# Attention over 9216 positions: a fourth PSUM slot at the start, and three first groups of two tiles

**Profiler page.** How to read it: one execution, slowest core, us unless ns; L and a number is a source line. 1 busy time by engine, 2 the same in 40 slices (tenths; PEclk the granted TensorE clock), 3 DMA queues, 4 the chain that set the end, 5 groups by cost and what they waited for, 6 DMA issues and landing times.

```text
span 2281.8 us, 50224 instructions
## 1 busy us (share of the span) xinstructions
PE 2268.0 (99%) x21992; PEld 1276.8 (56%) x21992; DVE 1913.5 (84%) x2171; ACT 1486.0 (65%) x2643; POOL 239.3 (10%) x196
## 2 busy tenths in 40 slices
PE   8999999999999999999999999999999999999999
PEld 2455555555555555555455555555555555555554
DVE  7888888888888888889888888888888888888886
ACT  6666666666666666666666666666666666666663
POOL 0100010001100010000100011000100011000100
PEclk9999999999999999999999999999999999999999
DMA  2000000000000000001120000000000000000001
GB/s 59 6 6 12 6 7 6 7 12 7 7 7 12 7 6 6 7 16 43 48 48 7 11 7 7 7 12 7 6 7 7 11 7 6 6 12 7 3 3 43
DMA packets 22203, 29.13 MB, mean 13 GB/s; under 512 B 4384, under 2 KB 16608, under 8 KB 21984
## 3 DMA queue, kind: packets, MB, share of 16 engines
q1 hardware_dynamic: 21360, 24.61, 4.1%
q10 hardware_dynamic: 624, 1.31, 0.2%
HBM read 16.56 MB, written 4.72 MB: 9 GB/s over the span
## 4 chain that ended last, share of the span: by engine, by line
PE 98%; DVE 1%; ACT 1%; DMA 0%; issue 0%; SPq 0%; DVEq 0%
PE ring L299 48%; PE zbank L308 48%; PE ring L308 1%; DVE neg_max L581 1%; ACT probs L475 1%; PE ring L381 0%; DMA raw<-x 0%; PE ring L371 0%; DVE bn L614 0%; PE ring L347 0%; DVE acc L573 0%; PE ring L390 0%; PE ring L396 0%; PE zbank L404 0%; SPq L199 0%
## 5 line engine op out<-in xcount | busy, mean ns | idle before, releaser
L475 ACT ACTIVATE probs<-ring,neg_max 128x1024 f32<-128x1024 f32 x1296 | 1434.0, 1111 | 749.2 <-DVE neg_max L581 749.2
L581 DVE TENSOR_REDUCE neg_max<-ring 128x1 f32<-128x1024 f32 x1296 | 1510.5, 1218 | 73.5 <-PE ring L299 72.4
L299 PE MATMUL ring<-raw,y 64*64 64x512 f32 x10368 | 1237.2, 590 | 5.9 <-ACT probs L475 5.2
L308 PE MATMUL zbank<-probs,v_scaled 64*64 64x512 f32 x10128 | 1220.4, 589 | 0.0
L299 PEld LDWEIGHTS ring<-raw,y 64*64 64x64 f32 x10368 | 621.6, 133 | 502.8 <-issue 430.2
L308 PEld LDWEIGHTS zbank<-probs,v_scaled 64*64 64x64 f32 x10128 | 612.7, 133 | 449.7 <-issue 449.5
L576 DVE TENSOR_TENSOR acc<-zbank,acc 128x512 f32<-128x512 f32 x395 | 273.2, 692 | 224.8 <-PE zbank L308 222.6
L681 POOL TENSOR_TENSOR v_scaled<-v,factor 128x192 f32<-128x192 f32 x144 | 161.9, 1152 | 1991.9 <-DVE factor L606 1991.9
L475 ACT ACTIVATION_READ_ACCUMULATOR probs<-ring,neg_max 128x1 f32 x1296 | 252.4, 195 | 0.0
L662 POOL TENSOR_SCALAR x_group<-x_group,mean,rstd 128x384 f32<-128x384 f32 x47 | 77.5, 1648 | 22.0 <-DVE rstd L526 22.0
L547 DVE TENSOR_SCALAR y<-ring,made_weights,rstd 128x192 f32<-128x192 f32 x47 | 22.4, 478 | 19.1 <-PE ring L381 19.1
(11 more groups left out here) (55 smaller groups left out, 104.9 us busy)
## 6 DMA issues: line engine op xcount, KB each, us to landing
x_group<-x SPq DMA_DIRECT2D x94, 96.0 KB, 2.5
out<-acc SPq DMA_DIRECT2D x36, 128.0 KB, 2.4
y<-y SPq DMA_DIRECT2D x94, 48.0 KB, 1.9
raw<-x SPq DMA_DIRECT2D x21, 128.0 KB, 2.6
stage<-x SPq DMA_DIRECT2D x18, 128.0 KB, 2.6
raw<-x SPq DMA_DIRECT2D x3, 256.0 KB, 7.0
raw<-x ACTq DMA_DIRECT2D x3, 256.0 KB, 5.1
raw<-x ACTq DMA_DIRECT2D x3, 128.0 KB, 7.6
```

Of the source, the lines that this page charges most:

```text
L299: last = nc.tensor.matmul(ring[half * C:(half + 1) * C, place_in, r * HALF:(r + 1) * HALF], y[rows, t % 2, m0:m0 + C], raw[rows, j, :], st ...
L308: last = nc.tensor.matmul(z_place(c, row)[h * C:(h + 1) * C, :], v_scaled[rows, group % 2, j, b, :], probs[rows, c % SLOTS, b, h * HALF:(h ...
L475: nc.scalar.activation(probs[:, (NCH * t + j) % SLOTS, b, :], ring[:, slot("scores", t, k), :], ACT.Exp, bias=neg_max[:, t % 2, k:k + 1], ...
L581: nc.vector.tensor_reduce(neg_max[:, t % 2, k:k + 1], ring[:, slot("scores", t, k), :], AX.X, ALU.max, negate=True).then_inc(max_taken, 1)
```

**Starting point.**

| what | value |
|---|---|
| time, median of 3 runs | 2283.79 us (2283.62 to 2284.01) |
| the profiled execution: its time, and its span | 2283.56 us, 2281.8 us |
| TensorE (PE) busy | 2268.0 us, 99% |
| VectorE (DVE) busy | 1913.5 us, 84% |
| ScalarE (ACT) busy | 1486.0 us, 65% |
| GpSimd (POOL) busy | 239.3 us, 10% |
| one addition of z to `acc` (L576), mean | 692 ns |
| TensorE's waits for ScalarE's exponential (L299 <- L475) | 5.2 us, 11 times |

**Reference program.**

```python
def conv1x1(x, w, b):
    return jnp.einsum('bchw,oc->bohw', x, w) + b[None, :, None, None]

def _L0_conv_ref(frame, theta_w, theta_b, phi_w, phi_b, W_w, W_b):
    x = conv1x1(frame, theta_w, theta_b).reshape(B, Cc, N).transpose(0, 2, 1)
    y = conv1x1(frame, phi_w, phi_b).reshape(B, Cc, N)
    scores = jnp.einsum('bnc,bcm->bnm', x, y)
    attn = jax.nn.softmax(scores, axis=1)
    z = jnp.einsum('bnm,bmc->bnc', attn, x)
    return conv1x1(z.transpose(0, 2, 1).reshape(B, Cc, H, Wd), W_w, W_b)

# _gn: group norm, 32 groups of 2 channels, eps 1e-5
x = x + _L0_conv_ref(_gn(x), theta_w, theta_b, phi_w, phi_b, W_w, W_b)
```

**Change tried.**

`TILES` gives the number of tiles of each group: in the first image three groups of two tiles and 22 of three, in the second 24 of three. So there are 49 groups. All sizes that were 3 become the group's own. `zbank` becomes the fourth slot of the ring and holds scores until chunk 10. The statistics of the second image are taken one turn earlier, are gathered by DMAs, and are aggregated without TensorE, the arithmetic on VectorE spread over several chunks. The last upper second product of one tile is moved, by two DMAs, to the lower partitions, so that it runs beside the other two; VectorE's lower addition of the last chunk comes after it. The last store is issued in two halves from SyncE and ScalarE. One of the warm-ups of TensorE before the first scores shrinks from 256 columns to 128.

```diff
+TILES = ((2,) * 3 + (3,) * 22, (3,) * 24)
...
-        ring = ctx.enter_context(nc.psum_tensor("ring", [P, RING, CHUNK], F32))
-        zbank = ctx.enter_context(nc.psum_tensor("zbank", [P, 2, HALF], F32))
+        ring = ctx.enter_context(nc.psum_tensor("ring", [P, RING + 1, CHUNK], F32))
+        zbank = ring[:, RING, :].rearrange("p (r n) -> p r n", r=2)
...
-                for b in range(G):
-                    filled.append(("scores", t, G * j + b))
+                if NCH * t + j == LOW_LAG:
+                    four_slots = len(filled)
+                for b in range(tiles[t]):
+                    filled.append(("scores", t, tiles[t] * j + b))
...
+        slot_of, held_before = {}, {}
+        newest = [(i - RING - 1, None) for i in range(RING + 1)]
+        for i, what in enumerate(filled):
+            s = newest.index(min(newest[0:RING + 1 if i < four_slots else RING]))
+            slot_of[what], held_before[what] = s, newest[s][1]
+            newest[s] = i, what
+        zbank_held = newest[RING][1]
...
+            def gather_bn():
+                sp.wait_ge(bn_taken, 2 * NCH)
+                for h in range(2):
+                    for e in range(PER_GROUP):
+                        for k in range(MEMBERS):
+                            sp.dma_start(group_bn[h * C + e:(h + 1) * C:PER_GROUP, k, :],
+                                         bn[k:P:MEMBERS, :, :].rearrange("p j s -> p (j s)")
+                                         ).then_inc(bn_gathered, 16)
...
-                for h in range(2):
+                for h in range(2 if c < LAST else 1):
                     sp.dma_start(out_halves[group // GROUPS, h, :, j, :],
                                  acc[h * C:(h + 1) * C, j, :]).then_inc(out_stored[j], 16)
...
+            sp.dma_start(moved_v, v_scaled[C:P, (TG - 1) % 2, NCH - 1, G - 1, :]).then_inc(moved, 16)
+            sp.dma_start(moved_probs, probs[C:P, LAST % SLOTS, G - 1, :]).then_inc(moved, 16)
...
+            def moved_product():
+
+                for h in range(2):
+                    last = nc.tensor.matmul(z_place(LAST, 0)[h * C:(h + 1) * C, :], moved_v,
+                                            moved_probs[:, h * HALF:(h + 1) * HALF], start=False, stop=True)
+                last.then_inc(moved_done, 1)
...
+                    if low == 0:
+                        pe.wait_ge(probs_made, units_before[zbank_held[1]] + zbank_held[2] + 1)
...
-            make_means(0, 2)
-            warm_up(HALF // 2)
+            make_means(2)
+            warm_up(HALF // 4)
...
-                        for k in range(G * j, G * j + G):
+                        for k in range(tiles[t] * j, tiles[t] * (j + 1)):
                             scores(t, k)
...
-                        if t == SWAP and j == 0:
-                            wait_slot("mean", 1)
-                            pe.wait_ge(half_stat_made, 2)
-                            make_means(1, slot("mean", 1))
...
+            act.wait_ge(added, LAST + 1)
+            act.dma_start(out_halves[B - 1, 1, :, NCH - 1, :], acc[C:P, NCH - 1, :]).then_inc(out_stored[NCH - 1], 16)
...
-                    if t == SWAP and j == 0:
-                        second_moment(1, slot("mean", 1))
-                    if t == SWAP and j == 1:
-                        inverse_root(1, slot("variance", 1))
+                    if t == SWAP - 1 and j == MOMENTS:
+                        aggregate_gathered()
+                    if t == SWAP - 1 and j == GUESS:
+                        guess_root(1, moments[:, 1, 1:2])
```

More of the change, by code:

```diff
@@ L22 @@
 UP_LAG = LOW_LAG + 1
-V_AT, V_STEP, Y_AT, Y_STEP = 192, 192, 256, 256
+V_AT, Y_AT = 192, 256
+V_STEP, Y_STEP = {2: 384, 3: 192}, {2: 384, 3: 256}
 ADD_LAG = UP_LAG + 1
@@ L26 @@
 WARM_UP = 4
+MOMENTS, GUESS, THIRD_ORDER, NEWTON = 2, 3, 4, 6
 RSQRT_GUESS = 0x5F3759DF
@@ L48, in attention_kernel @@
     UNITS = NCH * G
-    GROUPS = N // (P * G)
-    TG = B * GROUPS
+    GROUPS = len(TILES[0])
+    tiles = [n for batch in TILES for n in batch]
+    TG = len(tiles)
     GM = G * P
-    OWN = GM // 2
+    m_before = [P * sum(batch[:i]) for batch in TILES for i in range(len(batch))]
+    units_before = [NCH * sum(tiles[:t]) for t in range(TG + 1)]
+    firsts, lasts = (0, GROUPS), (GROUPS - 1, TG - 1)
+    PER_GROUP = C // NORM_GROUPS
+    MEMBERS = 2 * PER_GROUP
     SWAP = GROUPS - 1
@@ L55, in attention_kernel @@
     TAIL = TG * NCH - LOW_LAG
-    assert C * 2 == P and N % CHUNK == 0 and N % GM == 0 and B == 2
-    assert UNITS % RING == 0
+    assert C * 2 == P and N % CHUNK == 0 and B == 2
+    assert all(P * sum(batch) == N for batch in TILES) and max(tiles) == G
     with ExitStack() as ctx:
@@ L95, in attention_kernel @@
         bn = sb("bn", [P, NCH, 6])
-        half_stat = sb("half_stat", [P, B, 2])
-        mean = sb("mean", [P, B])
+        half_stat = sb("half_stat", [P, 2])
+        group_bn = sb("group_bn", [P, MEMBERS, NCH * 6])
+        moments = sb("moments", [P, B, 2])
         rstd = sb("rstd", [P, B])
-        second = sb("second", [P, B])
+        second = sb("second", [P, 1])
         variance = sb("variance", [P, 1])
@@ L133, in attention_kernel @@
         variance_read = sem("variance_read")
+        bn_gathered = sem("bn_gathered")
+        aggregated = sem("aggregated")
         rstd_made = sem("rstd_made")
@@ L166, in attention_kernel, with own @@
             for j in range(NCH):
-                for b in range(G):
-                    filled.append(("scores", t, G * j + b))
+                if NCH * t + j == LOW_LAG:
+                    four_slots = len(filled)
+                for b in range(tiles[t]):
+                    filled.append(("scores", t, tiles[t] * j + b))
                 if j == PREPARE and t < TG - 1:
                     filled.append(("yv", t + 1))
-                if t == SWAP and j == 0:
-                    filled.append(("mean", 1))
-                if t == SWAP and j == 1:
-                    filled.append(("variance", 1))
-        position = {what: i for i, what in enumerate(filled)}
+        for c in range(TAIL, LAST + 1):
+            filled.append(("z", c))
+        slot_of, held_before = {}, {}
[5 more added lines that the diff above has]
+        zbank_held = newest[RING][1]
         def slot(*what):
-            return position[what] % RING
+            return slot_of[what]
         def place(c):
             return c // NCH, c % NCH
+        def own(t):
+            return C * tiles[t]
         def z_place(c, row):
@@ L187, in z_place @@
                 return zbank[:, c % 2, :]
-            return ring[:, (len(filled) + c - TAIL) % RING, row * HALF:(row + 1) * HALF]
+            return ring[:, slot("z", c), row * HALF:(row + 1) * HALF]
+        moved_probs = raw[0:C, 0:2, :].rearrange("p j n -> p (j n)")
+        moved_v = raw[0:C, 2, 0:C]
         def turns(turn):
@@ L201, in load_group @@
             def load_group(batch, t, parity):
-                m0 = (t - batch * GROUPS) * GM
                 for h in range(2):
-                    sp.dma_start(x_group[h * C:(h + 1) * C, parity, :],
-                                 x[batch, :, bass.ds(m0, GM)]).then_inc(x_group_loaded[parity], 16)
+                    sp.dma_start(x_group[h * C:(h + 1) * C, parity, 0:P * tiles[t]],
+                                 x[batch, :, bass.ds(m_before[t], P * tiles[t])]
+                                 ).then_inc(x_group_loaded[parity], 16)
             sp.dma_start(narrow_sb[:, :], narrow_weights).then_inc(narrow_loaded, 16)
@@ L249, in turn @@
                             copy_y(t + 1)
+                if t == SWAP - 1:
+                    gather_bn()
                 for j in range(NCH):
@@ L252, in turn @@
                         load_raw(j)
-                    if j == PREPARE and t < TG - 1 and t != SWAP - 1:
+                    if j == PREPARE and t < TG - 1 and t != SWAP - 2:
                         copy_y(t + 1)
@@ L268, in wait_slot @@
             def wait_slot(*what):
-                if position[what] < RING:
+                held = held_before[what]
+                if held is None:
                     return
-                held = filled[position[what] - RING]
                 if held[0] == "scores":
-                    pe.wait_ge(probs_made, UNITS * held[1] + held[2] + 1)
+                    pe.wait_ge(probs_made, units_before[held[1]] + held[2] + 1)
+                elif held[0] == "z":
+                    pe.wait_ge(added, held[1] + 1)
                 elif held[0] == "first y":
@@ L294, in scores @@
                         pe.wait_ge(y_copied[t % 2], 32 * ((t + 1) // 2))
+                if t == 0 and k == 1:
+                    pe.wait_ge(yv_read, 2)
                 for r in range(2):
@@ L320, in second_products @@
                         pe.wait_ge(v_made, len(V_PIECES) * group + v_piece_at[at] + 1)
-                    if low >= 2 and t < TG:
+                    if low == 0:
```

(134 more changed lines are left out.)

75 lines of the change are left out of this document (39 added, 36 removed).

**Predicted.** VectorE was taken to bound the scores-only start with four slots, TensorE the rest. Terms -15.0, +9.5, -0.8 and +0.9 us sum to -5.4 us, giving 2278.4 us, range 2276.0 to 2281.2.

**Outcome.** New time over old: 0.9973, so close to no change.

The changed kernel takes 2278.27 us (median of 12 runs, 2276.88 to 2279.49) against 2283.98 us before: ratio 0.9973, interval 0.9966 to 0.998, or 5.7 us less. The profiled execution has a span of 2277.2 us, 4.6 us under that of before.

The account below looks back on a forecast made before the run.

Parts of the forecast that it names:

- short groups: Two-tile chunks at the start: each join of maxima and sums may stall TensorE, charged 0.9 us for three groups.
- first second product earlier: Start of the kernel: with 22 units of scores ahead instead of 33, second products begin 15.0 us earlier.
- eleven units of scores come back: After the start: eleven units of scores are deferred, not removed, and cost 11 x 0.86 = 9.5 us later.
- statistics off TensorE: Statistics of batch 1 (the second image): they move off TensorE, where nothing waited, with no term in the sum.
- end: last call and last store: Kernel end: TensorE's last single-row call loses a tile, the last store uses two queues; 0.8 us gained in all.
- the 2 us at each short group that the prediction feared: Strongest opposing case: VectorE's joins and waits for scaled v eat the gain, ending at 2284.5 us; slower by over 0.2%: 0.05.
- VectorE binds with four slots: Scores before the first second product: the ring no longer binds; VectorE does, at 3.50/3 = 1.17 us a unit.
- the first score starts at 18.0 us: Start of the kernel: first score at 18.0 us, since the warm-up and the first y and v shrink.
- 45.5 us for the first second product: End of the scores-only start: estimated after VectorE's eighteenth max near 41.2 us, joined sums, next max, exponential and a last score.

**Why the prediction was right, and which steps of it were not.**

**The main cause is the start: 22 units of scores instead of 33 run ahead of the first second product, and a fourth slot lets them follow each other at VectorE's pace.** A unit is the scores of one tile of 128 positions against one chunk of 1024. In that stage TensorE waits for exponentials; with second products to do it hardly does. Between the profiles of before and after, the first second product moves from 60.49 to 46.32 us, 14.17 us earlier, and the eleven units deferred cost 11 x 2.575/3 = 9.44 us later: 4.7 us net. The prediction had 15.0 and 9.5, a net of 5.5; the mechanism held.

Runs on another chip, where the kernel before took 2284.65 us, split the change, with the longer warm-up in each. With the change's end and statistics alone, three tiles in each group and three PSUM slots, the kernel took 2281.56 us, with groups of two at the start as well 2279.28, and with the fourth slot too 2277.81. These medians mix executions with and without a fall of TensorE's clock. Of the executions with a mean granted clock of 1.000 the four medians are 2283.82, 2281.67, 2279.27 and, from a single execution, 2277.17 us. So the end and the statistics bring about 2.2 us, the short groups 2.4 after their own cost, and the fourth slot 2.1: the start is two thirds of it.

**That the forecast of 2278.4 us met 2278.27 to 0.13 us is luck.** Two wrong terms nearly cancelled, the short groups, taken 1.7 us too low, and the statistics, taken 1.4 us too high. A fall of the clock that the prediction did not have took about 2 us in six of the twelve executions, and the median lies between those and the rest: at a mean granted clock of 1.000 the changed kernel took 2276.9 us, 1.5 under the forecast. The account of the two profiles, of which the one after has the fall and the one before has not:

| term | predicted, us | measured, us |
|---|---|---|
| first second product earlier | -15.0 | -14.17 |
| eleven units of scores come back | +9.5 | +9.44 |
| short groups | +0.9 | +2.6 (2.3 stalls, 0.35 for y and v of one more group) |
| statistics off TensorE | 0 | -1.39 |
| end: last call and last store | -0.8 | -1.0 (0.86 and 0.14) |
| sum | -5.4 | -4.5 (spans: -4.6) |

The first term holds the loss by the clock, so without the fall it would be nearer -16 us; that is an estimate from the 2.3 us between the executions at 1.000 and at 0.998. The 2.3 us of stalls are what is left of 46.32 to 151.78 us, the starts of the 1st and the 28th second product: 105.46 us, less 27 second products and 16 scores of two tiles at 1.717, 11 scores of three at 2.575 and three makings of y and v at 0.35, which is 103.2.

- *That each join of maxima and sums may stall TensorE in the short groups, as two-tile chunks take TensorE 3.44 us and VectorE 3.03.* Wrong place for most of it, and 0.9 us was too little; the 2 us at each short group that the prediction feared did not come, it is 2.6 us for all three. Where both scores and second products have two tiles, the chain shows 1.72 us after 1.72 us, and only 0.4 us is lost, beside two makings of y and v. The other 1.9 us are lost where scores have gone on to three tiles and second products, ten chunks behind, are still on two: 0.63, 0.44 and 0.83 us, between the second products at 102.33 and 111.54, 124.42 and 133.79, 138.08 and 151.78 us. A chunk there takes 4.30 us of TensorE against 4.19 of VectorE, with joins on top. The sum was made for the pure stage and not for the lag's mixture. With three slots, and the short groups put in the middle of the first image, the kernel took 2284.71 us instead of 2281.56 without any, and showed the same stretch there.
- *That the statistics move off TensorE, where nothing waited, at no gain.* That nothing waited was true and was the wrong question. TensorE is saturated there, so its own work is the path: 1.38 us of matmuls and slower neighbours. The group of that stretch went from 48.09 to 46.70 us, and issuing the three matmuls three times cost the kernel before 1.2 us.
- *That VectorE binds with four slots, at 1.17 us a unit (1.19 in the sum).* Right in kind, 1.10 to 1.13 us in size.
- *That the first score starts at 18.0 us, as the warm-up and the first y and v shrink.* Wrong: 18.89 in the profile. The shorter warm-up could bring nothing, since in the kernel before TensorE waited 0.5 us for VectorE's first weights ahead of the first y and v; these start at 17.34 us before and after. With TensorE's clock at half they then took 1.55 us instead of 1.21. With groups of three and three slots, in a trace with the clock at 1.00, the first score started at 18.68 us. The forecast 45.5 us for the first second product, measured at 46.32, was missed by little because the late first score and the fall work against VectorE's faster pace.
- *The end, 0.8 us.* It gave 1.0: 0.86 between the last scores and the last addition, in line with the tile taken from the single-row call, and 0.14 behind it, where the last store is issued from two queues. The two were not tried apart.

What sets off the fall of the clock near 16 us stays open. The warm-up of 256 columns put back did not remove it, and the start of the kernel before has it too in some executions.

**What to carry to other kernels.**

Where an engine is saturated, look at its own small instructions as well as at waits: three matmuls of one column, and the matmuls beside them, were worth 1.4 us, a quarter of the gain of 5.7. A pipeline whose second stage runs some chunks behind is never all of one size when sizes change; work out the balance for the mixed stretch, here large scores over small second products, and not only for each size by itself. When the sum comes out right, check its terms against the trace one by one. And where the clock differs between executions of one kernel, compare those with the same mean granted clock before reading a difference of 2 us.

**What was unexpected of the hardware.**

The granted clock of TensorE fell to 0.50 in some executions of the same kernel and not in others, at about 16.2 us in the trace of the changed kernel, though TensorE had been busy for all of the two us before, and was back at 1.00 about 7 us later. The times of the changed kernel spread by 2.6 us with it. The kernel before spreads as well: on the chip of the runs that split the change it took 2283.53 to 2284.29 us at a mean granted clock of 1.000 and 2285.88 to 2286.54 at 0.998. So a median depends on how many of its executions have the fall. In the twelve runs of each kernel on which the result rests, the changed kernel was above 2278.7 us in six, and the kernel before above 2286 in one. So 5.7 us rather understates the gain: between executions at 1.000 on one chip, with the longer warm-up put back, it is 2283.82 - 2277.17 = 6.65 us.

With four slots and groups of three, a wait of 1.9 us at the end of the first group came ahead of a second fall, which made ten matmuls take 4.09 us instead of 2.13. TensorE was busy for 1.69 of the 4 us before it; with three slots it was busy for 2.67 of the same 4 us, and the clock stayed at 1.00. By the medians the extra slot then ended 1.7 us behind three slots (2283.27 against 2281.56 us), while with groups of two it is 1.5 us ahead (2277.81 against 2279.28). At a mean granted clock of 1.000 the four-slot kernel with groups of three took 2279.50 us, in one execution, and the one with three slots 2281.67. So the clock, and not the slot, seems to turn the sign; that a second fall has a part in it is read from one trace, and that the wait sets it off was not tried.
